# Alternating the first heads' attends with the second heads' score batches in each attention chunk

**Profile.** How to read it: one execution, slowest core, us unless ns; L and a number is a source line. 1 busy time by engine, 2 the same in 40 slices (tenths; PEclk the granted TensorE clock), 3 DMA queues, 4 the chain that set the end, 5 groups by cost and what they waited for, 6 DMA issues and landing times. The chain is left out here.

```text
span 3139.0 us, 41878 instructions
## 1 busy us (share of the span) xinstructions
PE 2922.5 (93%) x14880; PEld 2393.5 (76%) x14880; DVE 1458.2 (46%) x1621; ACT 1034.7 (33%) x1319; POOL 819.0 (26%) x346
## 2 busy tenths in 40 slices
PE   8999999999999999999799999999969999936998
PEld 7888788787888878778688888888758778824666
DVE  2135534412114544531244444444457777778970
ACT  3123422412112332332233333333334444412433
POOL 4444444343444444444350000000020011000000
PEclk9999999999999999999899999999979999968999
DMA  4223244544223234444613333333254554374310
GB/s 153 95 94 98 90 134 136 192 137 145 94 95 99 88 101 145 129 147 141 214 55 82 82 103 107 93 94 106 93 170 184 182 203 151 141 291 168 161 63 1
DMA packets 237766, 396.95 MB, mean 126 GB/s; under 512 B 16625, under 2 KB 153841, under 8 KB 227954
## 3 DMA queue, kind: packets, MB, share of 16 engines
q1 hardware_dynamic: 236658, 395.74, 38.4%
q0 software_dynamic: 1024, 0.07, 0.1%
HBM read 284.59 MB, written 111.15 MB: 126 GB/s over the span
## 5 line engine op out<-in xcount | busy, mean ns | idle before, releaser
L206 POOL TENSOR_TENSOR w_lo<-raw,w_hi 128x1024 fp32r<-128x1024 f32 x272 | 674.9, 2481 | 849.9 <-ACT w_hi L222 849.9
L416 PE MATMUL acc<-act_hi,w_hi 128*128 128x512 f32 x1664 | 652.8, 392 | 28.8 <-DVE act_lo L378 14.4
L418 PE MATMUL acc<-act_hi,w_lo 128*128 128x512 f32 x1664 | 649.9, 391 | 0.0
L417 PE MATMUL acc<-act_lo,w_hi 128*128 128x512 f32 x1664 | 649.6, 390 | 0.0
L222 ACT ACTIVATE w_hi<-raw 128x1024 fp32r<-128x1024 f32 x272 | 287.9, 1059 | 947.4 <-PE acc L418 937.1
L416 PEld LDWEIGHTS acc<-act_hi,w_hi 128*128 128x128 f32 x1664 | 313.8, 189 | 100.2 <-DVE act_lo L378 15.8
L417 PEld LDWEIGHTS acc<-act_lo,w_hi 128*128 128x128 f32 x1664 | 313.8, 189 | 65.9 <-issue 1.0
L418 PEld LDWEIGHTS acc<-act_hi,w_lo 128*128 128x128 f32 x1664 | 313.6, 188 | 65.6
L908 PE MATMUL proj<-s_hi,wt_hi 128*128 128x512 f32 x512 | 205.5, 401 | 20.0 <-DMA s_lo<-s_scratch 15.8
L326 DVE TENSOR_SCALAR stage<-acc,bias 128x512 fp32r<-128x512 f32 x64 | 47.8, 746 | 364.6 <-PE acc L418 364.1
L659 POOL TENSOR_TENSOR pt<-w_t,mask 128x2048 f32<-128x2048 f32 x16 | 60.4, 3774 | 599.5 <-DVE w_t L859 599.5
(11 more groups left out here) (196 smaller groups left out, 4664.8 us busy)
## 6 DMA issues: line engine op xcount, KB each, us to landing
raw<-in_enc_w SPq DMA_DIRECT2D x272, 512.0 KB, 3.5
s_scratch<-stage SPq DMA_DIRECT2D x128, 256.0 KB, 4.3
s_hi<-s_scratch SPq DMA_DIRECT2D x16, 1024.0 KB, 4.8
s_lo<-s_scratch SPq DMA_DIRECT2D x16, 1024.0 KB, 6.9
o_scratch<-o_out SPq DMA_DIRECT2D x128, 128.0 KB, 2.4
o_scratch<-o_low SPq DMA_DIRECT2D x128, 128.0 KB, 2.4
head_o_hi<-o_scratch SPq DMA_DIRECT2D x16, 1024.0 KB, 8.3
head_o_lo<-o_scratch SPq DMA_DIRECT2D x16, 1024.0 KB, 10.4
```

The costliest lines, as they stand in the source:

```text
L206: pool.tensor_tensor(dst, raw[:, u, :], hi.bitcast(F32), ALU.subtract).then_inc(lo_done, 1)
L416: pe.matmul(acc[u][:, :], wh, hi[:, kk, :], start=kk == 0, stop=False)
L417: pe.matmul(acc[u][:, :], wh, lo[:, kk, :], start=False, stop=False)
L418: last = pe.matmul(acc[u][:, :], wl, hi[:, kk, :], start=False, stop=kk == KT - 1)
```

**Starting point.**

| what | value |
|---|---|
| median of three runs | 3143.75 us |
| the profiled execution's own time | 3140.79 us |
| its span | 3139.0 us |
| TensorE matmul busy | 2922.5 us, 93% of the span |
| TensorE weight load busy | 2393.5 us, 76% |
| VectorE busy | 1458.2 us, 46% |
| ScalarE busy | 1034.7 us, 33% |
| GpSimd busy | 819.0 us, 26% |
| mean granted TensorE clock | 0.974 of full speed |
| first and last start of a score matmul | 1587.2 and 2266.1 us |
| first and last start of an attend matmul | 1639.9 and 2293.3 us |

**Reference program.**

```python
ar = einsum('bhnd,bhmd->bhnm', qr, kr) + einsum('bhnd,bhmd->bhnm', qi, ki)
ai = einsum('bhnd,bhmd->bhnm', qi, kr) - einsum('bhnd,bhmd->bhnm', qr, ki)
mag = sqrt(ar ** 2 + ai ** 2 + 1e-08) * HD ** (-0.5)
w = softmax(mag, axis=-1)
out_r = einsum('bhnm,bhmd->bhnd', w, vr)
out_i = einsum('bhnm,bhmd->bhnd', w, vi)
```

**Patch.** In the programs of VectorE and TensorE, two attends of the first heads come ahead of each score batch of the second heads. Before, both score batches came first and the four attends after them. VectorE's `magnitudes` for the second heads now stands behind all four of `take_o_low`. ScalarE's program keeps its order, and no operation is added or left out.

```diff
@@ VectorE, body(c, last)
                 magnitudes(2 * c)
                 qk(c, 1, 2 * c)
                 for i in range(2):
+                    for g in (2 * i, 2 * i + 1):
+                        take_o_low(c, 0, g)
                     take_scores(c, 1, i)
                 magnitudes(2 * c + 1)
-                for g in range(G):
-                    take_o_low(c, 0, g)
                 if not last:
                     qk(c + 1, 0, 2 * c + 1)
@@ TensorE, body(c, last)
                 qk(c, 1, 2 * c)
                 for i in range(2):
+                    for g in (2 * i, 2 * i + 1):
+                        attend(c, 0, g)
                     scores(c, 1, i)
-                for g in range(G):
-                    attend(c, 0, g)
                 if not last:
                     qk(c + 1, 0, 2 * c + 1)
```

**Outcome.** Faster: a run takes 0.68% less time than it did.

The changed kernel takes 3120.07 us (median of 6 runs), the kernel before 3141.14 us (median of 6 runs): the ratio is 0.9932, with a 95% interval of 0.9919 to 0.9945, so 21 us are gained (17 to 25). The profiled execution took 3120.30 us with a span of 3118.5 us.

What follows compares the result with a forecast made beforehand. TensorE was taken to bound the attention, so its filled waits shorten the end: 8.0 + 11.4 - 0.8 = 18.6 us gained, perhaps 1 us more in the last chunk. Forecast 3124.5 us, between 3117 and 3131.

Steps and rivals of the forecast that it cites:

- The keys' wait: First score batch of the second heads waits for the last key tile to leave PSUM: 1.0 us per chunk, 8.0 us filled.
- The low part's wait: Third attend waits for VectorE to take the first low part: about 1.4 us per group, filled by one score batch.
- Fewer than 16 groups: Of 22.0 us over 16 groups of attends, the change touches only the first heads' 8 groups: 11.4 us gained.
- A charge of 0.1 us per chunk: TensorE in the changed stretch: two more changes of matmul shape cost 0.1 us per chunk, 0.8 us taken off the sum.
- The last chunk, perhaps 1 us more: Last chunk turns its magnitudes right behind the stretch; may gain 1 us more as ScalarE's copies end sooner.
- The later magnitudes have room: Magnitudes behind four low parts: root at 11 us into the stretch, TensorE's turn at 13.7 us, some 2.7 us of room.
- The strongest way to the other side: Denser TensorE gets a 5% lower clock over this stage's 700 us: 35 us cost, 3160 us; chance of slower 0.03.

**Why the prediction was right.**

The forecast was 3124.5 us, from a sum of 18.6 us and a possible 1 us more in the last chunk; measured were 3120.07 us and a gain of 21 us. Of the 4.4 us between forecast and measurement, 2.6 us lie in the start of the sum: it set out from 3143.75 us, the median of three runs, where six runs give 3141.14 us. The rest is a gain somewhat larger than forecast.

The main cause of the measured gain is that TensorE's two waits in each chunk are filled with work that was there already: in the trace its waits for the last key tile fell from 8.0 to 0.0 us and its waits for the low part that holds the PSUM bank of the third attend from 22.0 to 10.9 us. The spans differ by 20.5 us, and these 19.1 us are most of it. The rest of the account has three terms: TensorE waits 1.8 us less for the last magnitudes (4.5 to 2.7 us), its matmuls are busy 2.0 us less (2922.5 to 2920.5 us), and it waits 2.6 us more at the barrier before the next stage (12.5 to 15.1 us). Together that is 20.3 us.

**The keys' wait, 1.0 us per chunk, covered by 2.05 us of attends.** Right. With all four attends in front of both score batches, which fills only this wait, the kernel gained 8 us and the period of a chunk fell from 89.50 to 88.42 us, by 1.08 us.

**The low part's wait, 1.4 us per chunk, covered by one score batch.** Right: the low part was expected 3.4 us after the first attend starts, and TensorE back at the third attend after 3.97 us; it came back at 1899.80 - 1895.85 = 3.95 us and did not wait. That the two agree to 0.02 us is luck, as two errors cancel. The two attends took 1.87 us from their start to that of the scores, not 2.05; the score batch took 2.08 us to the start of the third attend, not 1.92. The 1.92 us is half of a row of 3.84 us that holds only 120 of the 128 matmuls of two batches. The whole row, which also shows the keys' wait, is:

```profile
1904.45 4.10 PE L957 MATMUL scp<-q,ks 128*32 128x64 f32 x128 [1.02 <-DVE ks L807]
```

With one score batch ahead of all attends and the other between the two pairs, which fills only this wait, the kernel gained 12 us and the period fell by 1.45 us, to 88.05 us. That it is the bank which is waited for, and not a busy VectorE, is shown by a third PSUM bank in the old order: the wait before the third attend went away with the same copies in the same order, 0.62 us were left before the fourth, and the kernel gained 16 us. The Trainium skill, Perfetto Trace Analysis, section Matmuls, advises that independent matmul groups rotate through different PSUM banks, so that copying out one overlaps the matmuls of the next; by that rule this trace agrees only as far as the rotation is long enough: two banks give 2.05 us of cover for 3.4 us of copying.

**Fewer than 16 groups: only the first heads' half of the 22.0 us.** Right. Before, the third attends of the first heads waited 1.40 to 1.47 us each, 11.6 us over 8 chunks where 11.4 were expected, and after the change not at all. The 10.9 us that are left all stand before attends of the second heads.

**A charge of 0.1 us per chunk for more changes of matmul shape.** The prediction took this off its sum for the two more times that TensorE changes between attends and scores. The term was mis-sized: nothing of it shows. Attends, scores, attends, scores follow each other at 1895.85, 1897.72, 1899.80 and 1901.78 without idle time, and the period fell by 2.59 us, where the two waits less the charge give 2.33. Over 8 chunks that is about 2 us of the 2.5 us by which the sum of 18.6 us fell short of the gain. The row of the keys' wait also gives the time a little small (1.0 us; filling it alone saved 1.08).

**The last chunk, perhaps 1 us more, as ScalarE's copies end sooner.** From its last key tile to the next stage it gained 3.0 us, where its share of the sum was 2.3 us: 0.7 us more. Putting the old order back in that chunk alone took the 3 us away again (45.0 us to the next stage, against 41.8). The net size is near the forecast, but in part by luck, as it is made of larger parts that the prediction did not have. TensorE turned the magnitudes 2276.40 - 2261.38 = 15.0 us after the last key tile before, and 2254.25 - 2243.65 = 10.6 us after it now, and its wait for them fell from 4.53 to 2.68 us:

```profile
2276.40 0.47 PE L964 MATMUL tp<-ident,mag 128*64 128x128 f32 x2 [4.53 <-ACT mag L750]
...
2306.23 0.76 PE L1308 MATMUL wops<-head_o_hi,head_wo_hi 128*128 128x512 f32 x1 [12.54 <-PEq L492]
```

```profile
2254.25 0.43 PE L964 MATMUL tp<-ident,mag 128*64 128x128 f32 x2 [2.68 <-ACT mag L750]
...
2285.49 0.77 PE L1308 MATMUL wops<-head_o_hi,head_wo_hi 128*128 128x512 f32 x1 [15.12 <-PEq L492]
```

The reason given fits this part: with all four attends ahead of the scores, which lets ScalarE's copies end sooner too, the wait was 2.49 us, and with one score batch ahead of the attends it stayed at 4.58 us. The second pair of attends of the second heads also ran at a higher granted clock (below), which the prediction did not have. In all the last attend's copy ended 5.6 us sooner; but 2.6 us of that were lost again at the stores that the sync engine issues. Here is the timeline of the sync engine in the last chunk, first of before, then of after (the span of a row is that of issuing all its transfers):

```profile
2273.51 12.86 SPq L604 DMA_DIRECT2D o_scratch<-o_out  x8
2286.41 5.47 SPq L604 DMA_DIRECT2D o_scratch<-o_low  x8
2294.82 5.24 SPq L604 DMA_DIRECT2D o_scratch<-o_out  x8
```

```profile
2255.48 13.11 SPq L604 DMA_DIRECT2D o_scratch<-o_out  x8
2268.64 5.36 SPq L604 DMA_DIRECT2D o_scratch<-o_low  x8
2274.04 5.28 SPq L604 DMA_DIRECT2D o_scratch<-o_out  x8
```

Before, the last stores waited for the attends: the queue stood still from 2291.88 to 2294.82. After, they start at once behind the others, at 2274.04, though ScalarE's last copy had ended at 2271.50. So after the change the chain of stores ends the stage, not the attends, and the next stage's wait at the barrier grew from 12.5 to 15.1 us.

**The later magnitudes have room.** Right. The root was expected at 11 us into the stretch and the turn at 13.7 us; they came at 1906.58 - 1895.85 = 10.7 us and 13.7 us. With VectorE's order alone changed and TensorE's left as it was, the kernel took 3142.00 us against 3141.47 us, so the order of VectorE is worth nothing by itself; that it has to go along with TensorE's follows from the two programs and was not run: the third attend waits for a low part, which VectorE must not take behind a score batch that TensorE makes only after that attend.

**The strongest way to the other side, a lower clock under denser work.** It did not come: the mean granted clock is 0.974 before and after. In the stretches around the chunk shown TensorE's matmuls are busy 31.43 of 34 us before, 31.90 of 32 us after, and the granted clock is full in both. The two rows, before and after (window, length, busy us of each engine, then the clock, the share of the DMA engines and GB/s):

```profile
1880.00:1914.00 34.00, 31.43 (x262) 25.94 (x262) 17.41 (x29) 12.95 (x18) 3.65 (x1) 1.00 0.33 123
```

```profile
1872.00:1904.00 32.00, 31.90 (x265) 26.52 (x265) 17.37 (x27) 15.24 (x20) 3.65 (x1) 1.00 0.34 131
```

**What to carry to other kernels.**

Where the busiest engine works through a ring of buffers, compare the work between two uses of one buffer with the time from its start to its release; here 2.05 us stood against 3.4 us, and independent work in between (2.08 us of scores) closes the gap, and one more buffer narrows it (to 0.62 us). If the program has another short wait near by, let the two blocks of work cover each other, change the order of the engine that releases the buffers along with it (argued from the programs here, not run), and check the latest consumer of what has moved back. Price the last round of a loop by itself: what follows it is not the loop's next round, and part of what it gains can be lost to a queue of stores.

**What the runs showed of the hardware.**

- TensorE changes between attends (128x128 weights, 128 columns) and scores (32-column tiles, 64 columns) with no cost that shows: with two more changes per chunk the period still fell by 2.59 us, no less than the 1.08 and 1.45 us that filling each wait alone gave.
- Copies out of PSUM took a little longer where TensorE went on with scores in other banks. ScalarE's two copies took 1.99 us together where TensorE stood idle during most of them (with VectorE's order alone changed) and 2.10 us with scores running; over the attention the mean of one copy rose from 1096 to 1131 ns and of one subtraction from 1079 to 1104 ns. Why was not tried: the denser order also brings ScalarE's and VectorE's other work closer together. The Trainium skill, PSUM — Partial Sum Buffer, section PSUM bank collisions raise a hardware error, has the rule to guard PSUM with semaphores by bank and quadrant, or more simply by bank; all these accesses keep to different banks, and no run here shows a collision.
- In the last chunk TensorE waits for about 11 to 13 us in three waits, and the granted clock then falls to the lower level: it was 0.50 of full speed from 2285.55 to 2289.30 us before, that is 1.2 of 2.4 GHz, against 1.00 from 2266.28 to 2268.30, and the matmuls of an attend come every 0.24 us instead of every 0.13. In the kernel before, after waits of 4.5, 2.3 and 6.0 us, both pairs of attends ran so:

```profile
2285.55 3.78 PE L979 MATMUL avp<-pt,v 128*128 128x128 f32 x16 [6.00 <-POOL pt L659]
...
2289.91 3.78 PE L979 MATMUL avp<-pt,v 128*128 128x128 f32 x16 [0.58 <-DVE o_low L827]
```

After the change, with the first of the waits at 2.7 us, the clock was back before the third attend (1.00 from 2267.76 to 2270.40 us):

```profile
2263.39 3.51 PE L979 MATMUL avp<-pt,v 128*128 128x128 f32 x16 [6.00 <-POOL pt L659]
...
2267.76 1.16 PE L979 MATMUL avp<-pt,v 128*128 128x128 f32 x8 [0.86 <-DVE o_low L827]
```

  This made the second pair of attends shorter, and is in the 5.6 us that the stores then took part of. The shorter first wait is not what it takes. With VectorE's order alone changed the waits were 4.6, 2.3 and 6.0 us, as in the kernel before, and the clock was back at the same place all the same:

```profile
2292.80 1.16 PE L979 MATMUL avp<-pt,v 128*128 128x128 f32 x8 [0.58 <-DVE o_low L827]
```

  That kernel's last chunk took 44.1 us instead of 44.85. What decides when the clock returns stays open.
